# Ten query splits moved from VectorE to GpSimd, two kinds of waits left out, two first loads on ScalarE's queue, and a new table of ranks

**Trace summary.** How to read it: one execution, slowest core, us unless ns; L and a number is a source line. 1 busy time by engine, 2 the same in 40 slices (tenths; PEclk the granted TensorE clock), 3 DMA queues, 4 the chain that set the end, 5 groups by cost and what they waited for, 6 DMA issues and landing times. The chain is left out here.

```text
span 624.5 us, 16270 instructions; the slowest of 8 cores (615.0 to 624.5 us)
## 1 busy us (share of the span) xinstructions
PE 551.0 (88%) x6382; PEld 263.4 (42%) x6382; DVE 503.9 (81%) x1032; ACT 463.8 (74%) x642; POOL 144.8 (23%) x310
## 2 busy tenths in 40 slices
PE   3878689989999999899999989998999999899982
PEld 2543234333446444354444434543345545433331
DVE  4875779999867778688879888999898898799704
ACT  2868247778888677876877878678889897778880
POOL 3632023000845260001011460155001303000000
PEclk9988769999999999899999989999999999999985
DMA  6268007960005957221000057325620101000000
GB/s 144 77 156 153 0 2 173 185 213 1 3 3 138 173 139 161 40 42 54 1 2 28 28 159 129 107 42 157 132 42 2 54 2 55 2 1 3 10 2 8
DMA packets 17539, 44.06 MB, mean 71 GB/s; under 512 B 1522, under 2 KB 6644, under 8 KB 17334
## 3 DMA queue, kind: packets, MB, share of 16 engines
q1 hardware_dynamic: 17432, 43.00, 29.3%
q0 software_dynamic: 32, 0.02, 0.0%
HBM read 27.67 MB, written 15.04 MB: 68 GB/s over the span
## 5 line engine op out<-in xcount | busy, mean ns | idle before, releaser
L1716 DVE TENSOR_REDUCE part_max<-work 128x1 f32<-128x512 f32 x576 | 360.0, 683 | 45.3 <-PE work L1416 44.4
L1549 ACT ACTIVATE probs<-work 128x1024 f32<-128x1024 f32 (+2 forms) x344 | 331.3, 1016 | 71.9 <-PE work L1323 65.3
L1342 PE MATMUL out_bank<-probs,vx 128*9 128x256 f32 (+2 forms) x2752 | 185.9, 384 | 3.9 <-ACT probs L1549 1.6
L1416 PE MATMUL work<-kx,qx 51*128 51x512 bf16 (+5 forms) x928 | 160.1, 327 | 8.2 <-DVE part_max L1716 4.6
L1323 PE MATMUL work<-qx,kx 51*128 51x256 bf16 (+3 forms) x1312 | 116.7, 275 | 20.4 <-ACT probs L1549 9.9
L1416 PEld LDWEIGHTS work<-kx,qx 51*128 51x128 bf16 (+1 forms) x928 | 48.0, 94 | 108.7 <-issue 59.8
L1342 PEld LDWEIGHTS out_bank<-probs,vx 128*9 128x9 f32 (+1 forms) x2752 | 59.7, 90 | 78.3 <-issue 37.6
L1323 PEld LDWEIGHTS work<-qx,kx 51*128 51x128 bf16 (+3 forms) x1312 | 55.3, 96 | 75.9 <-issue 20.2
L1934 POOL CAST max_part<-neg_max 128x8 bf16<-128x8 f32 x40 | 8.1, 202 | 293.9 <-DVE neg_max L1730 233.6
L1565 ACT CAST qx<-work 3x512 bf16<-3x512 f32 x80 | 45.7, 572 | 5.8 <-PE work L1455 4.6
L1975 POOL TENSOR_TENSOR rstd<-var_eps,half_neg 128x2 f32<-128x2 f32 x16 | 11.7, 729 | 119.8 <-DVE var_eps L1802 119.6
(11 more groups left out here) (150 smaller groups left out, 492.0 us busy)
## 6 DMA issues: line engine op xcount, KB each, us to landing
kx<-k_parts SPq DMA_DIRECT2D x48, 300.2 KB, 7.7
k_parts<-k_part SPq DMA_DIRECT2D x6, 1200.8 KB, 7.9
ctx_n<-in_ctxT_dram SPq DMA_DIRECT2D x6, 800.5 KB, 7.2
k_parts<-k_part SPq DMA_DIRECT2D x6, 800.5 KB, 7.8
k_parts<-k_part SPq DMA_DIRECT2D x6, 400.2 KB, 8.2
w_rest<-in_w_rest_dram SPq DMA_DIRECT2D x2, 930.0 KB, 16.7
phi<-in_mask_dram SPq DMA_DIRECT2D x2, 800.5 KB, 6.3
ctx_n<-in_ctx_dram SPq DMA_DIRECT2D x2, 768.0 KB
```

The source lines that it names most:

```text
L1342: last = nc.tensor.matmul(out_bank[HEAD_SUMS * h4:HEAD_SUMS * h4 + VW, seen], vx[k, j.b][0:m, tl, 4 * quad + h4, :], probs[0:m, slot, a, p ...
L1416: return nc.tensor.matmul(o_, qx[j.b][half, pair, 128 * i:128 * i + 128], kx[k, j.b][half, pair, at:at + n], start=start, stop=stop, tile_ ...
L1549: nc.scalar.activation(prob, score, ACT.Exp).then_inc(probs_ready.sem, 1)
L1716: nc.vector.tensor_reduce(part_max[:, slot - 2, h4, i, c:c + 1], s[:], AX_X, ALU.max).then_inc(free, 1)
```

**Old kernel.**

| | kernel before |
|---|---|
| median of 3 runs | 624.25 us |
| the profiled execution's own time | 626.26 us |
| its span on the slowest core | 624.5 us |
| spans of the 8 cores | 615.0 to 624.5 us |
| mean granted TensorE clock, 8 cores | 0.959 to 0.974 |
| TensorE matmuls busy | 551.0 us (88%) |
| VectorE busy | 503.9 us (81%) |
| ScalarE busy | 463.8 us (74%) |
| GpSimd busy | 144.8 us (23%) |

**Task.**

```python
def reference(x, ctx, mask, ...):
    x = layernorm(x + mha(x, x))                 # p = 0, self
    x = layernorm(x + mha(x, ctx))               # p = 1, cross, 1601 keys
    x = layernorm(x + relu(x @ w1 + b1) @ w2 + b2)
    x = x + mha(layernorm(x), causal=True)       # p = 2, self
    x = x + mha(layernorm(x), ctx)               # p = 3, cross
    x = x + relu(layernorm(x) @ W1 + b1) @ W2 + b2
    x = layernorm(x + mha(x, ctx, mask))         # p = 4, cross
    KV = einsum('bnd,bne->bde', elu(ctx), ctx)
    Z = 1 / (einsum('bnd,bd->bn', elu(x), elu(ctx).sum(1)) + 1e-6)
    return layernorm(x + einsum('bnd,bde->bne', elu(x), KV) * Z[..., None])
```

**Patch.** Four things are edited. `qsplit` (two subtractions and a cast on 128x256 elements, once per job) goes from VectorE's list to GpSimd's, and the planner's duration for it from 1.24 to 1.7. TensorE waits, ahead of a pair of score banks that were both last used by exponentials, only for the later of the two; ScalarE no longer waits ahead of an exponential for its probability slot, since the order of TensorE's list implies it (an assertion says so). The first weights and the bias rows of the values are requested by ScalarE's queue instead of SyncE's. The planner's constants and its whole table of ranks are replaced, so all lists come out in another order.

```diff
--- before.py
+++ after.py
@@ -177,7 +177,7 @@
     name, j = t[0], t[1]
     cross, causal = kind(j) == CROSS, j.p == CAUSAL
     if name == "load_x":
-        return [("sp", DMA_ISSUE, 0.45), ("dma", 0, 6.0)] if j.b else [("sp", 5 * DMA_ISSUE, 0.45), ("dma", 0, 3.2)]
+        return [("sp", DMA_ISSUE, 0.45), ("dma", 0, 6.0)] if j.b else [("sp", 3 * DMA_ISSUE, 0.45), ("dma", 0, 3.2)]
     if name == "clear":
         return [("sp", 2 * DMA_ISSUE, 0.9), ("bus", 6.0, 6.0), ("dma", 0, DMA_LATENCY)]
     if name == "load_ctx":
@@ -203,7 +203,7 @@
             last = ("act", 0.26, 0.37) if not cross else ("act", 0.15, 0.26) if tail else ("act", 0.475, 0.59)
         return [("pe", 0.47, 0.66) if not cross else ("pe", 0.24, 0.43) if tail else ("pe", 0.92, 1.1), last]
     if name == "qsplit":
-        return [("dve", 1.24, 1.33)]
+        return [("pool", 1.7, 1.7)]
     if name == "ksplit":
         if cross:
             d = {"masked": 1.03, "rest": 0.98, "part0": 0.68, "part1": 0.68, "part2": 0.92}[t[2]]
@@ -288,24 +288,24 @@
 
 
 
-U_MX = 1.0
+U_MX = 2
 
 U_ST = 6.0
 
-U_PV = 6.5
+U_PV = 5
 
 URGENCY = {"mt": 1,  "nm": 0.5, "qc": 1.5, "mx": U_MX, "mxt": U_MX - 0.5, "st": U_ST,
            "pv": U_PV, "kv": 1.5, "phik1": 1.5, "phik2": 5, "phik3": 5, "kproj": 5, "vproj": 4}
 
 SELF_LEAD = 1
 
-CLOSING = -28
+CLOSING = 2.2
 
 LATER = 0
 
 LATER1 = 1
 
-KEYS_FIRST = -6
+KEYS_FIRST = -7.5
 
 BANK_APART = 0.25
 
@@ -315,11 +315,11 @@
 
 EXP_HOLD = 0
 
-BATCH_LEAD = 0.0
-
-MX_BACK = 1
-
-HELD_RANK = -27.7
+BATCH_LEAD = 0.5
+
+MX_BACK = -17.5
+
+HELD_RANK = -52.7
 
 EXP_SELF = True
 
@@ -329,34 +329,31 @@
 
 
 RANK_OF = {
-    ('ff', 1, 1): 18.5,
-    ('kproj', 2, 0): -11, ('kproj', 4, 0): 17.5,
-    ('ksplit', 0, 0): -22,
-    ('kv', 4, 0): 6.5,
...
+    ('kproj', 0, 0): -0.5, ('kproj', 3, 0): 50.5, ('kproj', 3, 1): -37,
+    ('kr', 0, 1): -30.5,
...
+    ('pv', 1, 0): 212.5, ('pv', 1, 1): 281, ('pv', 3, 0): 125.5, ('pv', 3, 1): 107,
...
+    ('st', 0, 0): -167, ('st', 1, 0): 72, ('st', 1, 1): 165, ('st', 2, 0): -4.5, ('st', 3, 0): 88.5, ('st', 3, 1): 6.5,
...
 }
 
 
@@ -839,6 +836,16 @@
         if old is not None:
             self.wait_used(eng, old)
 
+    def wait_pair_free(self, eng, fills):
+
+        olds = [self.before[f] for f in fills if self.before[f] is not None]
+        scores = [f for f in olds if f[0] == "st"]
+        for f in olds:
+            if f[0] != "st":
+                self.wait_used(eng, f)
+        if scores:
+            self.wait_used(eng, max(scores, key=lambda f: self.emptied(f)[0].at(self.emptied(f)[1])))
+
     def wait_ready(self, eng, fill):
         eng.wait_ge(self.ready[BANK_OF[fill]], self.count[fill])
 
@@ -1016,6 +1023,11 @@
         post_a = Signal(sem("post_a"), [(a[1], x) for a in ORDER["act"] for x in scalar_steps(a)])
         out_stored = sem("out_stored")
 
+        at_pe = {t: n for n, t in enumerate(ORDER["pe"])}
+        for n, u in enumerate(all_steps[PROB_SLOTS:]):
+            old = all_steps[n]
+            assert at_pe["pv", old[0], old[1] // 2, old[2]] < at_pe[("st",) + u]
+
         def emptied(fill):
 
             name, j = fill[0], fill[1]
@@ -1180,10 +1192,8 @@
                 if name == "load_x":
                     sp.dma_start(x_t[j.b][:], t["xT"][j.b]).then_inc(x_loaded[j.b], 16)
                     if j.b == 0:
-                        sp.dma_start(w_first[:], t["w_first"]).then_inc(loaded[0], 16)
                         sp.dma_start(ctx_t, t["ctxT"][FIRST_CROSS.b]).then_inc(ctx_loaded.sem, 16)
                         sp.dma_start(w_next[:], t["w_next"]).then_inc(loaded[1], 16)
-                        load_rows(values_bias, 0, len(FIRST_ROWS))
                 elif name == "load_soon":
                     sp.dma_start(w_soon[:], t["w_soon"]).then_inc(loaded[2], 16)
                     load_rows(loaded[2], len(FIRST_ROWS), len(FIRST_ROWS) + len(SOON_ROWS))
@@ -1292,8 +1302,7 @@
                     if (j, pair, s) == score_steps(j, pair // 2)[0]:
 
                         pe.wait_ge(max_placed.sem, max_placed.at((j, pair // 2, 1)))
-                    for f in fills:
-                        ring.wait_free(pe, f)
+                    ring.wait_pair_free(pe, fills)
                     score = [z.rearrange("p (x n) -> p x n", x=2) for z in banks]
                     rows = ALL_ROWS if masked(j) else MASK_ROW
                     if j.p == CAUSAL:
@@ -1513,6 +1522,9 @@
 
         @block.scalar
         def _(act):
+            act.dma_start(w_first[:], t["w_first"]).then_inc(loaded[0], 16)
+            act.dma_start(rows[:, 0:len(FIRST_ROWS), :].rearrange("p r d -> p (r d)"),
+                          t["rows"][0:len(FIRST_ROWS) * D].partition_broadcast(128)).then_inc(values_bias, 16)
             act.wait_ge(loaded[0], 16 * N_LOADS[0])
 
             for c, w in (("q", wq[0]), ("k", wk[0])):
@@ -1536,10 +1548,6 @@
                     pair, s = task[2], task[3]
                     n = step_no[(j, pair, s)]
                     act.wait_ge(scores_ready.sem, scores_ready.at((j, pair, s)))
-                    if n >= PROB_SLOTS:
-
-                        old = all_steps[n - PROB_SLOTS]
-                        act.wait_ge(probs_used.sem, probs_used.at((old[0], old[1] // 2, old[2])))
                     m = TAIL_ROWS if s == "tail" else 128
                     low, high = [ring.bank(f) for f in fills]
                     score = work_banks[0:m, low:high + 1:high - low, :].rearrange("p a (x n) -> p a x n", x=2)
@@ -1736,14 +1744,6 @@
                     wait_quad_maxima(dve, j, quad)
                     nc.vector.tensor_tensor(neg_max[:, slot, 1, :], neg_max[:, slot, 1, :], neg_max[:, slot, 2, :], ALU.min)\
                         .then_inc(max_ready.sem, 1)
-                elif name == "qsplit":
-                    dve.wait_ge(q_ready.sem, q_ready.at((j, 1)))
-                    nc.vector.tensor_tensor(q_full[:], q_full[:], q_part[:, 0, :], ALU.subtract).then_inc(q_split.sem, 1)
-                    dve.wait_ge(q_split.sem, q_split.at((j, "rest")))
-                    apart(dve)
-                    nc.vector.tensor_copy(q_part[:, 1, :], q_full[:]).then_inc(q_split.sem, 1)
-                    dve.wait_ge(q_split.sem, q_split.at((j, "part1")))
-                    nc.vector.tensor_tensor(q_part[:, 2, :], q_full[:], q_part[:, 1, :], ALU.subtract).then_inc(q_split.sem, 1)
                 elif name == "ksplit" and k == SELF:
                     split_keys(dve, nc.vector, j, *task[2:])
                 elif name == "kr":
@@ -1897,6 +1897,15 @@
                 if name == "ksplit" and k == CROSS:
                     split_keys(pool, nc.gpsimd, j, *task[2:])
                     own = (k_split[k].sem, k_split[k].at(task[1:]))
+                elif name == "qsplit":
+                    pool.wait_ge(q_ready.sem, q_ready.at((j, 1)))
+                    nc.gpsimd.tensor_tensor(q_full[:], q_full[:], q_part[:, 0, :], ALU.subtract).then_inc(q_split.sem, 1)
+                    pool.wait_ge(q_split.sem, q_split.at((j, "rest")))
+                    apart(pool)
+                    nc.gpsimd.tensor_copy(q_part[:, 1, :], q_full[:]).then_inc(q_split.sem, 1)
+                    pool.wait_ge(q_split.sem, q_split.at((j, "part1")))
+                    nc.gpsimd.tensor_tensor(q_part[:, 2, :], q_full[:], q_part[:, 1, :], ALU.subtract).then_inc(q_split.sem, 1)
+                    own = (q_split.sem, q_split.at((j, "part2")))
                 elif name == "amask":
 
                     pool.wait_ge(mask_all, 16)
```

More of the change, by code:

```diff
@@ L331 @@
 RANK_OF = {
-    ('ff', 1, 1): 18.5,
-    ('kproj', 2, 0): -11, ('kproj', 4, 0): 17.5,
-    ('ksplit', 0, 0): -22,
-    ('kv', 4, 0): 6.5,
[L336 to L339, removed]
[10 rows of a table removed]
[L350 to L359, removed]
+    ('kproj', 0, 0): -0.5, ('kproj', 3, 0): 50.5, ('kproj', 3, 1): -37,
+    ('kr', 0, 1): -30.5,
+    ('ksplit', 0, 1): -39.5, ('ksplit', 1, 0): 5, ('ksplit', 4, 1): -16,
+    ('load_ctxn', 4, 0): 26.5,
+    ('load_x', 0, 0): 27,
+    ('mt', 1, 1): 44, ('mt', 2, 0): -76.5,
+    ('mxt', 3, 0): 11, ('mxt', 4, 1): -17,
+    ('mxt', 3, 1, 1): -7, ('mxt', 4, 0, 3): 4.5, ('mxt', 4, 1, 3): -5,
[9 rows of a table added]
+    ('qproj', 0, 0): 5,
[6 rows of a table added]
+    ('vproj', 1, 1): 60, ('vproj', 3, 1): 59, ('vproj', 4, 1): -6,
 }
```

**After the run.** New time over old: 0.9892, so faster.

The changed kernel takes 617.87 us (median of 4 runs, 615.72 to 619.71) against 625.12 us before (4 runs). The ratio is 0.9892, 95% interval 0.986 to 0.9925: faster by 1.1%, some 7 us. Some executions fall in a slower state, in which the cores of one die show a lower granted clock; the times and ratios here are of the others alone.

A forecast was written before the change was run, and what follows sets the result against it. TensorE was taken to limit most of the span, short of work at both ends. Head 2.5, waits 0.5 and order 4 us sum to 7 us, from 624.25 to about 617 us; range 607 to 628 us.

The forecast's parts named there:

- The head: Start of the span: bias rows requested earlier and query split on GpSimd let the split begin some 3 us sooner; 2.5 us.
- The order: From 50 to 100 us: the new order fills a third of TensorE's 11.94 us idle time; 4 us.
- The move: Ten query splits to GpSimd: latency costs 5 us at most, TensorE waited only 8.4 us for splits; plus and minus even.
- GpSimd's latency: Query splits on GpSimd: two subtractions and the cast take some 0.5 us more per job, 5 us at most for ten.
- The waits left out: Waits dropped, mostly on engines that something else holds anyway; counted as 0.5 us gained.
- The last chain through the normalizations: Last 14.5 us of the span: serial in either order, so no gain there.
- The strongest way to the other side: Late exponentials or maxima in middle layers, or one batch's chain alone last; about 631 us; over 1% slower: chance 0.15.

**Why the prediction was right in its time and wrong in most of its steps.**

The kernel became faster by 7.25 us (625.12 to 617.87 us), since a new order of tasks and edits of the code came together, above all the move of the query splits from VectorE to GpSimd. Neither the order nor the edits do it alone: the old order with all code edits took 622.63 us (ratio 0.9958), the new order with the old code 623.6 us (0.9984), both together 0.9892. The new order with all ten splits back on VectorE took 623.02 us (0.9961), and with the ninth alone back 620.83 us (0.9928).

The runs show the cause in one place, around 417 us. There the ninth query split stands in VectorE's list in a row of maxima, which free the banks that TensorE fills next. On VectorE it made TensorE wait for a bank for 1.18 to 1.27 us on every core, and behind it the clock of six to eight of the eight cores fell; on GpSimd no such wait shows. With the new order the stretch of 83 to 87 us around it, between two normalizations, takes 83.5 us with the split on GpSimd and 85.4 us with it alone on VectorE (means over 8 cores). The edits save 2.9 us in this stretch with the new order and 0.9 us with the old one, so 2 of the some 3 us that only the combination brings lie here.

Of the order's own gain, where it lies is known only in part. It brings the first layer's quads of maxima closer, a lead of 3.4 us by 52 us, but by marks of this kind (the start of the same GpSimd instruction, here the cast that opens the splitting of a quad's maxima, later the powers in the normalizations, as means over 8 cores) the changed kernel's lead is down to 1.3 us by 295 us, and 2.3 us are gained again by 387 us. Why it is lost and won back was not tested.

- Forecast 617 us, as 2.5 us at the head, 0.5 us for waits left out, 4 us for the order from 50 to 100 us, and nothing for the move as such. The time was right; the shares were not. That their errors cancelled is luck: two of the terms, taken alone, were worth far less than forecast, and some 3 us came from a term that the sum doesn't have, order and edits together.
- The head, 2.5 us from the earlier bias rows and the split on GpSimd. This step failed. The split did begin 3.7 us sooner (8.07 against 11.80 us), but it began at 7.05 to 8.34 us on VectorE too, once the new order had put it ahead of the bias rows. With the two loads back on SyncE's queue the kernel took 618.57 us (0.9897), and with all splits back on VectorE the last cast of the first layer's maxima was still at 51.5 us (mean of 8 cores; 52.0 in the changed kernel, 55.5 before). All edits together, in the old order, left that cast at 55.3 us. The early lead is the order's.
- The order, 4 us. The size holds only with the edits in place (622.63 to 617.87 us, 4.8 us); with the old code the order is worth about 1 us. The mechanism failed: it was forecast to fill idle TensorE time from 50 to 100 us. That idle time stayed (11.94 us before, 12.09 after, on the slowest cores), and the step between the last cast of the first layer and the next one grew from 32.9 to 33.7 us. What did change in that stretch is the granted clock, from 0.79 to 0.86, for which the forecast has no term; what it is worth no run tells.
- The move, plus and minus even. This is the step that failed most. It was argued from TensorE's total wait for the split, 8.4 us. What counts is what the split does to the maxima behind it on VectorE: with the ninth alone there, TensorE stood 1.26 us for a bank, and on six of eight cores its clock fell as well. In the new order the engine of the ten splits is worth 0.7%, 4.3 us. GpSimd's latency was forecast well: 0.5 us more for a split, against 1.98 and 1.33 us measured, 0.65 us. The subtraction of 256 columns took 0.67 us, where 0.6 us was scaled down from the one of 400.
- That GpSimd is the slower engine here is also what the Trainium skill says, in "GPSIMD Engine Reference", section 4.1: elementwise work with two inputs is about twice as slow there and belongs on VectorE. This trace agrees in the direction, with 0.67 against 0.42 us, a factor of 1.6. Moving the work paid all the same, as TensorE waited for VectorE behind the ninth split.
- The waits left out, 0.5 us. Not settled: with both kinds put back the kernel took 619.93 us (0.9917, 0.9898 to 0.9935), an interval that overlaps the changed kernel's (0.986 to 0.9925), and 614.7 against 614.1 us as the mean over the cores.
- The last chain through the normalizations, unchanged. Right: in the last 14.5 us TensorE is busy for 3.10 us, 3.14 before.
- The strongest way to the other side was a middle in which the new order leaves TensorE with gaps. Such a gap does exist, of 1.2 to 1.3 us between 415 and 425 us, as soon as the ninth split is on VectorE; the edit of the engine is what closed it. The 631 us given for this case doesn't add up: the 5 us of latency lead from 624.25 to 629.25 us, and the rest has no term. It also lies outside the stated range.

Left open: how the other 2 us of the ten splits divide (up to 387 us the first eight show no cost on VectorE), and whether a better place for the ninth split on VectorE would have done as well. The runs put it where it was planned for GpSimd. In the old order it stood elsewhere among the maxima, and TensorE waited 0.51 us there (core 2).

**What to carry to other kernels.**

When a change moves work to another engine and reorders everything at once, run the two halves by themselves before giving credit: here they bring 0.4% and 0.2% alone and 1.1% together. The price of a small task on a busy engine is not the wait for its own result but what queues behind it, so look at the engine's list around each one: a 1.3 us task in the middle of reductions that free TensorE's banks cost 1.2 us, and more where the clock fell, while eight such tasks elsewhere showed no cost. A microsecond won at the head of a chain is worth nothing until the marks further down show that it is still there: of the changed kernel's lead of 3.5 us at 52 us, 1.3 us were left at 295 us.

**What the runs showed of the hardware.**

A pause of TensorE can cost twice, and whether it does differs between cores that run the same program at the same time. With one query split back on VectorE, TensorE stood 1.26 us on core 5 and 1.25 us on core 0. Behind that pause core 5 kept the full 2.4 GHz and core 0 fell to half of it: 24 equal matmuls took 1.48 and 2.77 us, and the stretch that followed shows a granted clock of 0.66. The times of the 84 to 87 us between two normalizations come in steps, 84.0 us without the fall and 85.6 with it. The Trainium skill, "TensorE: Matmul & The Clock Gate", Part 1, names these two levels, has the idle engine at the lower one, and says that the moment at which the clock rises varies from run to run. The traces agree on the two levels, and show the moment of a fall to vary between cores.

The metric is the slowest of eight cores, so such falls weigh on it. In the changed kernel the four cores without one between 387 and 470 us (granted clock 1.00) end after 612.6 to 615.0 us, the four with one (0.98) after 616.6 to 617.9 us. The same four cores show two more falls that the others don't, at 360 us (0.83 from 355 to 365 us) and at 480 us (0.76 from 478 to 485 us), and three falls at 1.2 us or more make about the difference. That spread is as large as several of the effects measured here, and events that are matched across all eight cores tell more than the span of one.
